# Two transformer blocks on eight cores: first q and k weights as two transfers, smaller feed-forward pieces, and new task orders

**Profiler page.** The page is one execution under the profiler, slowest core; times in us unless marked ns, Lnnn a source line. Parts: engine busy times, 40 slices in busy tenths (PEclk is TensorE's granted clock), DMA queues, the critical chain, the costliest instruction groups (busy, mean ns, idle before and its releaser), DMA issues.

```text
span 137.3 us, 3372 instructions; the slowest of 8 cores (135.7 to 137.3 us)
## 1 busy us (share of the span) xinstructions
PE 121.4 (88%) x1250; PEld 102.1 (74%) x1250; DVE 85.8 (62%) x223; ACT 77.9 (57%) x221; POOL 44.5 (32%) x61
## 2 busy tenths in 40 slices
PE   2398979999999999999999799989689986999593
PEld 1283867788996889979999799869567765677492
DVE  0664588988956886667588981265874354954510
ACT  3135598988487779996887884117105600066331
POOL 3533815775532304678031981120100012000110
PEclk9999999999999999999999999999999999999959
DMA  4999999600000000000000000000000000000000
GB/s 129 231 300 246 352 352 303 231 7 2 5 0 0 5 0 5 0 2 0 5 2 0 5 0 0 0 7 0 0 5 0 0 5 0 0 0 5 0 0 19
DMA packets 3567, 7.63 MB, mean 56 GB/s; under 512 B 416, under 2 KB 1600, under 8 KB 3424
## 3 DMA queue, kind: packets, MB, share of 16 engines
q1 hardware_dynamic: 3040, 6.59, 15.9%
q10 hardware_dynamic: 400, 0.44, 1.4%
q0 software_dynamic: 112, 0.39, 1.2%
HBM read 7.36 MB, written 0.07 MB: 54 GB/s over the span
## 4 chain that ended last, share of the span: by engine, by line
PE 78%; DVE 11%; issue 3%; ACT 3%; DMA 2%; POOL 2%; DVEq 0%; ACTq 0%; POOLq 0%
PE bank L720 11%; PE bank L694 10%; PE bank L633 9%; PE bank L743 8%; PE bank L592 5%; PE bank L672 4%; PE bank L755 4%; PE bank L645 3%; PE bank L682 3%; PE bank L553 3%; PE bank L568 3%; PE bank L768 2%; DVE z L883 2%; PE bank L533 2%; DMA x_res<-in_x 2%
## 5 line engine op out<-in xcount | busy, mean ns | idle before, releaser
L486 POOL TENSOR_TENSOR probs<-probs,rd 128x512 f32<-128x512 f32 x26 | 26.7, 1041 | 26.9 <-DVE rd L939 26.7
L810 ACT ACTIVATE probs<-bank,neg_max 128x256 f32<-128x256 f32 x64 | 29.6, 478 | 4.4 <-DVE neg_max L932 4.3
L932 DVE TENSOR_REDUCE neg_max<-bank 128x2 f32<-128x512 f32 (+1 forms) x40 | 25.6, 682 | 4.1 <-PE bank L633 3.1
L459 POOL TENSOR_TENSOR rstd<-ve,half_neg 128x1 f32<-128x1 f32 x10 | 5.5, 553 | 47.1 <-DVE ve L878 47.1
L694 PE MATMUL bank<-consts,probs 128*128 128x128 f32 x128 | 17.9, 276 | 0.0
L694 PEld LDWEIGHTS bank<-consts,probs 128*128 128x128 f32 x128 | 14.3, 140 | 2.7 <-issue 1.9
L833 ACT ACTIVATE probsT<-bank 128x512 f32<-128x512 f32 x16 | 8.4, 600 | 13.9 <-PE bank L682 13.9
L720 PE MATMUL bank<-probsT,v 128*64 128x128 f32 x256 | 15.1, 274 | 0.2 <-issue 0.2
L720 PEld LDWEIGHTS bank<-probsT,v 128*64 128x64 f32 x256 | 13.9, 137 | 1.0 <-issue 0.7
L810 ACT ACTIVATION_READ_ACCUMULATOR probs<-bank,neg_max 128x1 f32 x64 | 13.4, 210 | 0.0
L743 PE MATMUL bank<-wo_s,o_un 128*128 128x128 f32 x80 | 10.8, 282 | 0.9 <-DVE o_un L964 0.8
(11 more groups left out here) (110 smaller groups left out, 239.9 us busy)
## 6 DMA issues: line engine op xcount, KB each, us to landing
wo_s<-in_wo SPq DMA_DIRECT2D x1, 1024.0 KB, 14.1
wqk_sa_f<-in_wqk_sa SPq DMA_DIRECT2D x3, 256.0 KB, 6.5
wv_sa_s<-in_wv_sa SPq DMA_DIRECT2D x1, 512.0 KB, 8.2
wq_ca_s<-in_wq_ca SPq DMA_DIRECT2D x1, 512.0 KB, 12.4
w_0s<-in_w SPq DMA_DIRECT2D x1, 512.0 KB, 15.0
wo_s<-in_wo SPq DMA_DIRECT2D x1, 512.0 KB, 10.8
w_1s<-in_w SPq DMA_DIRECT2D x2, 256.0 KB, 9.6
v<-in_wk_ca SPq DMA_DIRECT2D x1, 384.0 KB, 10.8
```

The costliest lines, as they stand in the source:

```text
L486: nc.gpsimd.tensor_tensor(probs[:, g % PROBS_SLOTS, :, :], probs[:, g % PROBS_SLOTS, :, :], rd[:, g % SLOTS, :].unsqueeze(2).to_broadcast( ...
L810: last = fn(probs[:, g % PROBS_SLOTS, j, :], score_bank_of(g)[:, j * S:(j + 1) * S], ACT.Exp, bias=neg_max[:, g % SLOTS, j:j + 1], accum_o ...
L932: nc.vector.tensor_reduce(minus, scores, AX.X, ALU.max, negate=True).then_inc(max_done, 1)
```

**Starting point.**

| what | value |
|---|---|
| time, median of 3 runs | 140.5 us (140.0 to 153.32) |
| time of the profiled execution | 139.12 us |
| span of its slowest core | 137.3 us (cores: 135.7 to 137.3) |
| TensorE (PE) busy | 121.4 us, 88% |
| VectorE (DVE) busy | 85.8 us, 62% |
| ScalarE (ACT) busy | 77.9 us, 57% |
| GpSimd (POOL) busy | 44.5 us, 32% |
| chain that ended last, by engine | PE 78%, DVE 11%, issue 3%, ACT 3%, DMA 2%, POOL 2% |

**Task.**

```python
# x: (4, 256, 128), context: (4, 256, 96), 16 heads
h = layernorm(x);  x = attention(h, h) @ wo + bo + x            # self
h = layernorm(x);  x = attention(h, context) @ wo + bo + x      # cross
h = layernorm(x)
# layer 0: p = h @ ff_w1 + ff_b1;  a, gate = p[:512], p[512:]
#          x = (a * gelu(gate)) @ ff_w2 + ff_b2 + x
# layer 1: x = gelu(h @ w1.T + b1) @ w2.T + b2 + x
# attention: softmax(q k^T * d**-0.5) v, per head
```

**Patch.**

- Of the first quarter of layer 0's q and k weights (128x2x256, 256 KB) the q half is loaded from SyncE's queue and the k half from ScalarE's, each with a semaphore; q00 and k00 each wait for their own. SyncE's queue had carried both in one transfer.
- Layer 0's second tile: gate and up of 4 column blocks of 128 become gate01, up01 (blocks 0, 1) and gate02, up02 (blocks 2, 3), in this order on TensorE.
- Layer 1's `up` (up10, up11 of two blocks each, two banks) becomes four tasks of one block, each with its own bank and semaphore step.
- All four sequences are new. By count: `warm00` 15 to 11 (4 to 2 of them ahead of q00), `warm40` 9 to 8, `warm50` 5 to 10. Of the 32 blocks of layer 0 VectorE normalises 16 and GpSimd 16 (before 6 and 26); ScalarE copies 14 transposed blocks (before 16).

The core of the diff:

```diff
-        warm00 ln01 warm00 ln00 warm00 warm00 q00 k00 v00 v03 q03 P00 k01 q01 q02 k02 P01 k03 v01 P02 T00 T01 k11 v02
...
-        P31 PV20 PV21 P32 o20 o21 P33 T30 warm00 warm00 T31 ln20 T32 v50 gate00 T33 T34 up00 T35 T36 down00 T37 PV30
-        PV31 o30 o31 ln30 warm00 warm00 warm00 k40 ln21 warm00 q40 gate01 up01 warm00 down01 P40 ln31 warm00 warm00 k41
...
-        E57 PV50 PV51 PV52 PV53 r50 o50 warm50 o51 warm50 warm50 ln50 warm50 warm50 up10 up11 down10
+        ln00 warm00 ln01 warm00 q00 k00 warm00 v03 v00 warm00 k02 q01 P00 k01 q02 k03 q03 P01 P02 T00 T01 v02 v12 P03
...
+        T26 T27 P30 P31 PV20 PV21 P32 P33 T30 T31 o20 T32 T33 o21 PV30 warm00 ln20 T34 T35 gate00 T36 T37 up00 PV31
+        down00 o30 o31 ln30 k40 warm00 ln21 warm00 q40 gate01 up01 gate02 up02 down01 P40 ln31 warm00 k41 warm00 warm00
...
+        PV53 warm50 warm50 warm50 r50 warm50 warm50 o50 o51 warm50 warm50 ln50 warm50 warm50 warm50 up10 up11 up12 up13
+        down10
...
 DVE_NORMS = frozenset((
-    10, 12, 14, 15, 24, 26,
+    0, 3, 5, 8, 9, 10, 13, 19, 20, 23, 24, 25, 26, 28, 29, 31,
 ))
...
+def pieces_of(u, i):
+    return (i,) if u else ((0, 1, 2, 3), (0, 1), (2, 3))[i]
+
+def piece_at(u, tile, c):
+    if u:
+        return ("up", 1, c), 0
+    return (("up", 0, 0), 3 - c) if tile == 0 else (("up", 0, 1 + c // 2), 1 - c % 2)
...
-                for j in (0, 1, 3):
+                sp.dma_start(wqk_f[:, 0, 0, :], wqk_sa[0, :, 0, :]).then_inc(wq_first_loaded, 16)
+                for j in (1, 3):
                     sp.dma_start(wqk_f[:, j, :, :], wqk_sa[j, :, :, :]).then_inc(wqk_loaded[j], 16)
...
-                            pe.wait_ge(wqk_loaded[0], 16)
+                            pe.wait_ge((wq_first_loaded, wk_first_loaded)[which], 16)
...
-                        for c in range(4) if u == 0 else (2 * i, 2 * i + 1):
-                            o = gate_of(i, c) if kind == "gate" else b[:, c * P:(c + 1) * P]
-                            last = mm(o, w[:, c * P:(c + 1) * P], h_of(3 * u + 2, tt), start=True, stop=True)
-                            if (kind, i, c) == ("gate", 1, 1):
-                                last.then_inc(side_ready, 1)
+                        for c in pieces_of(u, i):
+                            last = mm(b[:, c * P:(c + 1) * P], w[:, c * P:(c + 1) * P], h_of(3 * u + 2, tt), start=True, stop=True)
                         last.then_inc(side_ready, 1)
...
                 act.dma_start(full(consts), consts_in).then_inc(consts_loaded, 16)
+                act.dma_start(wqk_f[:, 0, 1, :], wqk_sa[0, :, 1, :]).then_inc(wk_first_loaded, 16)
...
-                        for c in (2 * i, 2 * i + 1):
-                            fn(hidden[:, c, :], b[:, c * P:(c + 1) * P], ACT.Gelu, bias=cols[:, MLP_B1 + c:MLP_B1 + c + 1]).then_inc(act1_ready, 1)
+                        fn(hidden[:, i, :], b[:, i * P:(i + 1) * P], ACT.Gelu, bias=cols[:, MLP_B1 + i:MLP_B1 + i + 1]).then_inc(act1_ready, 1)
```

**Effect.** Run time went up by 1.2%.

The changed kernel takes 141.94 us (median of 10 runs, 141.25 to 143.17), the kernel before 140.27 us. The ratio is 1.012, with a 95% interval of 1.008 to 1.016. Medians are of all executions; ratios and intervals leave out slow ones, in which one group of four cores was over 1% longer than the other at a lower clock or the time was over 1.5% above the fastest, and the profiled execution of the changed kernel is one of these. The forecast was 137.6 us.

The account below looks back on a forecast made before the run. TensorE was taken as busy almost without a gap from about 20 to 87 us, leaving early gaps, norms and tail: 0.3 + 0.9 + 0.5 + 0.75 = 2.45 us, perhaps 0.4 more; 140.5 - 2.9 = 137.6 us, between 135.6 and 139.8.

Parts of the forecast that it names:

- The split transfer is not what q00 waits for: Start of the kernel: loading the first q and k weights in two transfers was said not to set when q00 begins.
- Start, 0.3 us won: Ahead of q00: dropping half of the four dummy instructions lets it begin some 0.3 us earlier; its matmuls stay at 3.7 us.
- 0.4 us more from the new order: Before 20 us: reordering the first products was said to win perhaps 0.4 us.
- The strongest way to lose: Start: with two dummies fewer ahead of q00, first products run slowly for longer, 141.5 us; slower by over 2%: chance 0.06.
- The first tile's norm, 0.9 us won: Middle: PV30 covers the 0.77 us wait for ln20 and two dummies (0.44 us), winning 0.9 us.
- Second tile's feed-forward, 0.5 us won: Second tile's gate and up in halves: two of VectorE's four products finish while TensorE computes the second half, winning 0.5 us.
- Tail, 0.75 us won: Serial tail around up1: 0.3 us from the last GELUs in single pieces, plus half of 0.9 us from a kept-up clock.
- The 0.45 us for a clock kept up: Tail: five more dummies around r50 and o50 may keep the clock up, giving 0.9 us; half of it was counted.
- The prediction's own price for it, 0.9 us: Tail: the full gain claimed if five more dummies keep the clock up, from eight matmuls at 1.72 against 0.9 us.

**Why the prediction was wrong.**

**The cause.** The change moved half of the first q and k weights to ScalarE's DMA queue. That made the v weights, which follow on SyncE's queue, land 10.2 us after their issue, on the mean of the eight cores, instead of 9.0 us. TensorE needs them right behind the first q and k products, so it waited; in the profiled execution, on the four cores where the waits added up to 2.4 to 2.7 us its granted clock then read 0.50 (1.2 GHz) for some 3 to 7 us, and on the four that waited 0.2 to 1.6 us it stayed at 1.00. The first scores product started at 17.5 us on average instead of 15.0 us, and at 19.2 us on the slowest core. All executions show the same: 3.6 of the eight cores ran under the full clock in an execution, against 2.1 before, while the cores that kept it ended at 136.0 us instead of 137.0 us or more. The proof is in two runs. The split of the transfer alone, put into the kernel before, made it slower by 2.3% (1.3 to 3.4%, from two executions against ten). Undone in the changed kernel alone, it took the ratio from 1.012 to 0.998 (0.991 to 1.004). And with three products that don't need them put ahead of the v products, the changed kernel was 0.7% faster than the kernel before (139.5 us, ratio 0.993, 0.989 to 0.997), though the v weights landed as late. How the loss divides into the wait itself and the lower clock behind it, no run shows.

**"The split transfer is not what q00 waits for": the step that failed.** With this sentence the prediction put the split at nothing, and it looked only at q00, the first q product. The sentence is nearly true and misses the point: the transfer behind it landed 1.2 us later, and with the split undone the first scores product came at 15.9 us on average instead of 17.5 us. The two halves did land early, 3.0 to 3.2 us after issue on core 5, and q00 started at 7.1 us on average instead of 8.1 us; with the transfer whole again it started at 7.3 us. What counted was the next transfer that TensorE needs. The page of the slowest core of the kernel before showed no wait for it. The traces of cores 1, 2 and 7 of the same execution did: 1.29, 0.85 and 1.78 us until the v weights landed. Earlier q and k products ahead of a transfer that sets the pace only lengthen the wait, and here the transfer became later too.

The Trainium skill, page "DMA: Bandwidth & Descriptors", section "Issuing engines are not separate DMA queues", says that transfers from several engines interleave on the same 16 DMA engines, so that a second issuing engine saves only issue time. The runs agree on what is saved: with both halves on SyncE's queue the v weights were issued at 3.05 us, with the k half on ScalarE's at 2.58 us. And they add a price: in the first case the v weights landed 9.1 us after issue, in the second 10.6 us (cut into q and k), and cut by partitions over the two queues 11.1 us.

**Start, 0.3 us won, and 0.4 us more from the new order: both missed.** The first q product did start earlier, by 1.0 us, but nothing came of it. The order v03, v00, dummy, k02, q01 has 3.6 us of TensorE between the first v product and the first scores product at full clock; the old one had 2.7 us (12.51 to 15.20 us on core 1). Of these 0.9 us, 0.7 us are six product instructions that only moved from behind the scores product to ahead of it, and the rest is the dummy. With the transfer whole again the scores product still came 0.8 us later than before the change, and the kernel only equalled the one before.

**The strongest way to lose: a number that came near by luck.** I had named first products that run slowly for longer, with 141.5 us, and gave slower by over 2% a chance of 0.06. The time was 141.94 us, but I had blamed the two missing dummies ahead of the first q product. The split alone, with all dummies in place, had the highest clear ratio, 1.023, and what ran slowly on the late cores were the v products behind the wait. Seven more dummies in the wait kept the granted clock at 1.00 up to 20 us in the profiled execution and gained nothing (ratio 1.013): on two cores they ran at half speed, 3.75 us for 16 instructions, and on four they held up the v products themselves.

The Trainium skill, page "TensorE: Matmul & The Clock Gate", section "HAM oscillation — how this bites in real kernels", describes waits for a DMA after which TensorE resumes at half rate. The trace agrees: 3.75 us for four v instructions after 2.5 us of waiting on one core, 1.96 us after 0.93 us on another.

**The first tile's norm, 0.9 us won: less than half of it.** The wait of 0.77 us for the norm ahead of gate00 is gone, and from the first scores product to the end of the second tile's output products the undisturbed core 5 needs 1.1 us less. But 0.7 us of this is the six product instructions that now run ahead of that stretch (24 of them in it instead of 30), so 0.4 us is won. The two dummies that the prediction counted as covered, 0.44 us, stand elsewhere in the same stretch: it has four dummy instructions before and now. And there is a new wait of 0.54 us: ScalarE's table load of 1.28 us and its GELUs now stand ahead of the second PV product of the last unit.

**Second tile's feed-forward, 0.5 us won: right.** From the first gate product to the statistics of the sum it takes 3.36 us instead of 3.79 us on core 5, 0.43 us less. The prediction left out what the dummies had done that went from ahead of this stretch: three stood ahead of the k product for layer 1 (k40), where TensorE now idles 1.26 us. On 4 of the 32 cores in the four profiled executions with the new orders the granted clock then read 0.50 for 3.4 us, and the 16 gate and up instructions took 3.5 to 3.7 us instead of 2.05 us; on none of the 32 cores in the four with the old orders did it. None of the four is in the changed kernel's own profile, and no run puts those dummies back alone.

**Tail, 0.75 us won: a third of it on a core that keeps its clock.** From the last attention's statistics to the final addition core 5 needs 4.91 us instead of 5.14 us, 0.23 us less, which is the GELU that moved forward. The 0.45 us for a clock kept up were not there to win in the profiled execution: the clock of 0.50 around the last up products was that of core 0 alone, and the core that ended next was only 0.1 us ahead of it (137.2 and 137.3 us). Other executions differ. In the four profiled ones with the old orders the clock read 0.50 at this place on 8 of 32 cores, which then needed 1.0 to 1.6 us more from the first scores product to the end; in the four with the new orders on none. So there was something to win on a quarter of the cores. That the five more dummies won it is not shown, since no run changes them alone. The prediction's own price for it, 0.9 us, is more than its rows give (1.72 us less half of 1.92 us is 0.8 us).

Added up, core 5 needs 1.4 us less from the first scores product to its end: 1.1, 0.4 and 0.2 us in these stretches, less 0.3 us behind the final addition (2.33 instead of 1.99 us to the end of the span, though the store lands after 1.57 us as before; why is open). Without the 0.7 us that only moved ahead, this is 0.7 us of about 2.1 predicted. At the start, where 0.7 us of gain was predicted, the first scores product came 2.5 us later on average and 4.5 us later from the slowest core before to the slowest now.

**What to carry to other kernels.**

Before a weight transfer is split or moved, list the transfers behind it and what waits for each of them; the one that the engine needs next may be the one that pays. In a program on several cores look at the same stretch on every core, and at every core's mean clock in all executions: a wait that the slowest core's page hides, or a slow clock that only it has, turns the sum around. And when a landing time sets the pace, put products ahead that need other data, since dummies in the gap can become the new wait.

**What was not expected of the hardware.**

- 128 KB on a second queue delayed a 512 KB transfer on the first by 1.6 to 2.1 us (10.6 and 11.1 us against 9.0 us), though the transfers ahead of it had the same bytes in all. From 4 to 12 us the DMA engines of a core moved 271 GB/s on average before the change and 243 GB/s with the split alone. That does not tell the cases apart by itself: with both halves on one queue it was 256 GB/s and the weights landed after 9.1 us, with the cut by partitions 252 GB/s and 11.1 us. The cause of the delay is open.
- The granted clock column doesn't show every slow stretch. In the changed kernel the eight instructions of q00 and k00 took 3.75 us on six cores, 3.28 us on core 4 and 2.79 us on core 2, all at a granted clock of 1.00. With the split alone one core (4) took 3.75 us for them and 3.75 us again for the four of the v products, against 1.96 us on a core at full speed, with 1.00 in all its windows up to 20 us; core 0 took 3.67 us for these four, also at 1.00. So the counts of fallen cores before 20 us are too low. The duration of one form of instruction tells more than the column there.
